# A two-block transformer on one core: one projection ahead of each out-projection, and the next norm's pieces in another order

## Chip, cores and metric

The kernel runs on one core of one Trainium2 chip. The time is that of the device in microseconds (us). The profile shows one execution; its matmul ends are modelled.

## What is computed

Input x has 2 x 1024 tokens of 128 channels, all in float32. Each of two layers is pre-norm:

```
x = x + attention0(layernorm(x))   # 32 query heads on 16 key/value heads of 64, ALiBi, causal, out-projection
x = x + ffn0(layernorm(x))         # 384 hidden, silu(gate) * up, integer weights scaled by 1/127
x = x + attention1(layernorm(x))   # 16 heads of 64, causal, out-projection and bias
x = x + moe(layernorm(x))          # 8 experts, top 2; an expert over capacity is dropped
```

layernorm subtracts the mean and divides by sqrt(variance + 1e-5), without weights. With these inputs no expert stays under its capacity, so that of the last layer only the gating is executed.

## The kernel before

There are five stages, each a block in which every engine has its own instruction list; a block ends when all engines are through: `begin` (first norm, V of layer 0), `loop` for attention 0, `middle` (feed-forward 0, norm, V of layer 1), `loop` for attention 1, and `mixture` (gating). Synchronisation is by semaphores that are awaited by count.

**The attention loop.** A unit is a pair of heads of one batch; layer 0 has 32 units, layer 1 has 16. A unit has eight steps t = 0 to 7, one for each tile of 128 queries, and step t has t + 1 key tiles, so that its rows grow from 128 to 1024 columns. At global step s the engines work on several query tiles at once, in an order written out by hand:

- TensorE (`tensor`): transposes of the probabilities of e = s - 3 (`turn`, L511; two 64-column halves per tile, and two chunks c = 0 and 1 where there are more than four key tiles), `scores` of s (L484, three products of split operands), `turn` of chunk 1, the out-projection `out(q)` (L541, eight 128-column passes) if one is due, the projections due (`project`, L454 to L456, three 512-column fp32r matmuls each), then probabilities times values (`values`, L528).
- ScalarE (`scalar`): copies half of each transposed chunk (`move`, L597), Exp of both heads (L588), rounds each projection (L579), copies the finished attention output O (L622) for the out-projection.
- VectorE (`vector`): reciprocal of the row sums (`recip`, L686), subtraction that gives a projection's low part (L654), the other half of the transposed chunks (L677), bias and maximum (`most`, L666), and the out-projection's addition to x (`add`, L695). A step begins with `recip(s - 2)` and the split of the last step's first projection; `add` stands near its end, ahead of the split of the second.
- GpSimd (`gpsimd`): multiplies the probabilities by the reciprocal (L407), one instruction per head, and TensorE's `turn` waits for each.

Projections are due at t = 0 (Kh1 and Qh1 of the running unit, into the upper halves of S[0] and S[1]) and at t = 2 (Kh0 and Qh0 of the next unit, same places). An out-projection covers four query tiles: q odd falls on t = 0, q even on t = 2, so each is beside two projections. Its result goes to the next bank of a ring of three (`core.ring`); `wait_free` lets it write when the fill three places back was emptied. At t = 0 and 2 that is the first half of chunk 0, which ScalarE's L597 empties. At t = 0 to 2 the second half of chunk 1 uses a spare half of S instead of the ring.

**The tail.** Steps late = s - n = 0 to 9 finish the last query tiles, and the next norm's first three groups of four token tiles (G, G + 1, G + 2) are spread into them by `norm_scalar` and `norm_vector`. A group goes through: `stats` (VectorE: sum and negative mean, L124, L125), `square` (ScalarE: four squares with sums, L162), `variance` (VectorE, L131), `root` (ScalarE: Sqrt, L170), `scale` (VectorE: reciprocal and one correction, L137 to L141), `apply` (GpSimd, L148, in the order G, G + 1, G + 2), `turn` (TensorE, L189), `round` (ScalarE, L176) and `rest` (VectorE, L155). The out-projections of the tail fall on late = 0, 2 and 8 and have no projections beside them; after the last one TensorE turns G + 1 and G + 2. In loop 0 `norm_scalar` also makes ScalarE load Silu's table for the next stage (L642).

Of the kernel before, what the change touches and what calls it, by code (L numbers as in the profile page):

```python
# [29 lines left out]
LANES = 4  # L30
# [31 lines left out]
def wait(eng, sem, value):  # L62

    if isinstance(value, int) and value <= 0:
        return
    eng.wait_ge(sem, value)
# [142 lines left out]
class Attention:  # L209
# [224 lines left out]
    def tensor(self, pe):  # L434
        nc, core, n = self.core.nc, self.core, self.n

        def project(u, m):
            p, b, k = u // BATCH, u % BATCH, (u // BATCH) % 2
            part, half = 1 - m % 2, m // 2
            tok = slice(b * SEQ + half * 512, b * SEQ + (half + 1) * 512)  # L440
            if m == 0:
                wait(pe, self.w_ready, p + 1)
            if half == 0:
                wait(pe, self.split_lo, self.split_count(u, m) - 2 + 1)
            elif u > 0:
                wait(pe, self.maxed, 2 * (QT * u - 1) + m % 2 + 1)
            else:
                wait(pe, self.split_lo, self.split_count(u, m) - 2 + 1)
            if m != 2:
                e = (QT * (u - 1) - 2, QT * (u - 1) - 1, None, QT * u - 3)[m]  # L450
                if e >= 0:
                    self.wait_emptied(pe, self.fill["turn", e, 1, 1])
            out = core.S[m % 2][:, 512:1024]
            nc.tensor.matmul(out, self.w_hi[k][:, part, :], self.xh[:, tok], start=True, stop=False)  # L454
            nc.tensor.matmul(out, self.w_lo[k][:, part, :], self.xh[:, tok], start=False, stop=False)
            nc.tensor.matmul(out, self.w_hi[k][:, part, :], self.xl[:, tok], start=False, stop=True)\  # L456
                .then_inc(self.projects, 1)

        def scores(s):
            u, t = s // QT, s % QT  # L460
            if t % 4 == 0:
                wait(pe, self.split_lo, self.split_count(u, 1 if t == 0 else 3) + 1)
            products = []
            for c in self.chunks(s):
                k0, k1 = c * 512, min((c + 1) * 512, (t + 1) * P)
                kh, kl = self.split_of(u, 2 * c)
                qh, ql = (q[:, t % 4 * P:(t % 4 + 1) * P] for q in self.split_of(u, 1 + 2 * (t // 4)))
                products += [(c, i, q, k, k0, k1) for i, (q, k) in enumerate(((qh, kh), (qh, kl), (ql, kh)))]
            if t == 4 and u == self.units - 1:
                for e in (s - 6, s - 5):  # L470
                    self.wait_emptied(pe, self.fill["turn", e, 1, 1])
            lead = 3 if t >= 5 else 0
            for j in range(len(products) + lead):
                for h in range(2):
                    i = j - lead * h
                    if not 0 <= i < len(products):
                        continue
                    c, part, q, k, k0, k1 = products[i]
                    if part == 0:
                        wait(pe, self.maxed, 2 * (s - 1) + h + 1)  # L480
                        if t == 4 and c == 1 and h == 0 and u + 1 < self.units:
                            wait(pe, self.split_lo, self.split_count(u + 1, 1) + 1)
                    rows = slice(h * D, (h + 1) * D)
                    mm = nc.tensor.matmul(core.S[h][:, k0:k1], q[rows, :], k[rows, 0:k1 - k0],  # L484
                                          start=(part == 0), stop=(part == 2))
                    if i == len(products) - 1:
                        mm.then_inc(self.scored, 1)

        def wait_spare(s):

            u, t = s // QT, s % QT
            if t == 0:
                wait(pe, self.maxed, 2 * s)
            elif u < self.units:
                wait(pe, self.split_lo, self.split_count(u, 1 + t) + 1)

        def turn(e, c):


            rs = [self.fill["turn", e, c, half] for half in range(2)]  # L500
            tiles = range(4 * c, min(4 * c + 4, e % QT + 1))
            for h in range(2):
                wait(pe, self.normed, 2 * e + h + 1)
                for k in tiles:
                    for half in range(2):
                        if h == 0 and k == tiles[0]:
                            self.wait_free(pe, rs[half])
                            if half == 1 and c == 1 and e % QT >= 5:
                                wait_spare(e + LAG)
                        rows, col = slice(half * D, (half + 1) * D), (h * len(tiles) + k - tiles[0]) * D  # L510
                        mm = nc.tensor.transpose(self.bank(rs[half])[:, col:col + D],  # L511
                                                 self.prob[h][e % 4][rows, k * P:(k + 1) * P], core.ident[rows, rows])
                        if h == 1 and k == tiles[-1]:
                            mm.then_inc(self.filled, 1)
# [18 lines left out]
        def out(q):  # L533
            p = q // 2 // BATCH
            wait(pe, self.o_copied, q + 1)
            if q % 4 == 0:
                wait(pe, self.w_o_loaded[p % 2], 16 * (p // 2 + 1))
            r = self.fill["out", q]
            self.wait_free(pe, r)
            for k in range(4):  # L540
                mm = nc.tensor.matmul(self.bank(r)[:, k * C:(k + 1) * C], self.o_sb[q % 2][:, k * P:(k + 1) * P],  # L541
                                      self.w_o[p % 2][:], start=True, stop=True)
            mm.then_inc(self.filled, 1)
# [3 lines left out]
        for s in self.steps():  # L547
            e = s - LAG
            turns = self.chunks(e)
            if 0 in turns:  # L550
                turn(e, 0)
            if s < n:
                scores(s)
            if 1 in turns:
                turn(e, 1)
            if (q := self.outed(s)) is not None:
                out(q)
            for pj in self.projected(s):
                project(*pj)
            q, tiles = self.values_due(s)  # L560
            for k in tiles:
                values(q, k)
            if self.ffn is not None and 3 <= s <= 5:
                self.ffn.turn(pe, s - 3)
            if s == n + 6:
                self.norm.turn(pe, self.group)
# [60 lines left out]
    def norm_scalar(self, act, late):  # L627


        norm, G = self.norm, self.group  # L630
        if -4 <= late < 0:
            norm.square(act, G, range(late + 4, late + 5))
        if late == 2:
            norm.square(act, G + 1)
        if late == 3:
            norm.root(act, G)
            norm.root(act, G + 1)
            norm.square(act, G + 2)
        if late == 4:
            norm.root(act, G + 2)  # L640
            if self.ffn is not None:
                self.core.nc.scalar.activation(norm.first_use[:], self.core.ones_row[:, 0:1], ACT.Silu)  # L642
        if late == 6:
            norm.round(act, G)

# [71 lines left out]
    def norm_vector(self, dve, late):  # L719
        norm, G = self.norm, self.group  # L720
        if late == 0:
            norm.variance(dve, G)
        for g in {-5: (0,), 2: (1, 2)}.get(late, ()):
            wait(dve, self.dve_moved, self.emptied[self.fill["out", self.n // 4 - 4 + g]][1])
            norm.stats(dve, G + g)
        if late == 3:
            norm.scale(dve, G)
            norm.variance(dve, G + 1)
            norm.scale(dve, G + 1)
        if late == 4:  # L730
            norm.variance(dve, G + 2)
            norm.scale(dve, G + 2)
        if late == 6 and G // 4 < 3:
            norm.rest(dve, G)
# [751 lines left out]
```

## Time and profile before

| | |
|---|---|
| median of three runs | 1454.29 us (1450.84 to 1455.58) |
| profiled execution, its own time | 1454.91 us |
| its span, first to last instruction | 1453.1 us |
| mean granted TensorE clock | 0.993 of full |
| busy in the span | TensorE 97%, VectorE 77%, ScalarE 74%, GpSimd 44% |

Times in a timeline are counted from the span's start. A matmul's busy time includes the modelled drain of the array, so that neighbours overlap: 0.22 us for a 64-column transpose of which a new one starts every 0.06 us.

### The profile page before, as it was taken

The page shows a single profiled execution, that of the slowest core. Times are in us where ns is not written, and L with a number is a line of the kernel's source. Part 1 is how long each engine was busy: PE and PEld are TensorE (multiplying, and loading weights), DVE is VectorE, ACT ScalarE, POOL GpSimd, SP SyncE. Part 2 cuts the span into 40 slices and gives each one's busy share as a digit, 9 for nine tenths or more (in the row PEclk, how much of TensorE's full clock was granted, in tenths as well). Part 3 has the DMA queues.
Part 4 walks back from the last instruction along what each step waited for, and adds up shares of the span by engine and source line. Part 5 has one row for each costly group of instructions (what it writes and reads, how often), then busy time and mean ns, then how long its engine had stood idle before and what let it go on. Part 6 is the DMA issues. An engine that isn't in the chain of part 4 may idle for free. (4 is left out here: it accounts for less than half of the span.)

```text
span 1453.1 us, 39320 instructions
## 1 busy us (share of the span) xinstructions
PE 1408.4 (97%) x14538; PEld 969.9 (67%) x14538; DVE 1125.5 (77%) x3001; ACT 1080.8 (74%) x2623; POOL 636.6 (44%) x924
## 2 busy tenths in 40 slices
PE   8999999999999999999999999898999999999997
PEld 7666766766766766766766766576667667667665
DVE  6777887877877877877877878567778778778784
ACT  5877777777777777777777777567777777777774
POOL 2444444444444544544544544443444444444442
PEclk9999999999999999999999999999999999999998
DMA  2000000000000000000000000100000000000001
GB/s 55 21 2 7 7 2 7 7 2 7 8 2 7 7 2 7 8 2 7 7 2 7 5 2 2 28 0 5 2 7 7 2 7 7 2 7 4 2 2 30
DMA packets 19581, 11.05 MB, mean 8 GB/s; under 512 B 7864, under 2 KB 19136, under 8 KB 19392
## 3 DMA queue, kind: packets, MB, share of 16 engines
q1 hardware_dynamic: 19392, 8.53, 2.2%
q8 instruction: 118, 1.93, 0.5%
q14 instruction: 71, 0.58, 0.1%
HBM read 7.48 MB, written 1.05 MB: 6 GB/s over the span
## 5 line engine op out<-in xcount | busy, mean ns | idle before, releaser
L407 POOL TENSOR_SCALAR a_prob<-a_prob,a_recip 128x128 f32<-128x128 f32 (+7 forms) x768 | 564.4, 747 | 716.9 <-DVE a_recip L686 716.9
L588 ACT ACTIVATE a_prob<-a_prob,a_neg_max 128x128 f32<-128x128 f32 (+7 forms) x768 | 595.1, 775 | 141.9 <-DVE a_neg_max L666 135.6
L666 DVE CUSTOM_DVE_ANT_0 a_prob<-scores,att_rel 128x128 f32<-128x128 f32 (+7 forms) x768 | 549.8, 753 | 121.1 <-PE scores L484 120.8
L528 PE MATMUL O<-a_PT,att_V 128*64 128x512 f32 (+3 forms) x2304 | 433.8, 498 | 0.0
L511 PEld LDWEIGHTS TP<-ident,a_prob 64*128 64x128 f32 x4040 | 245.8, 138 | 135.9 <-issue 127.8
L511 PE MATMUL TP<-ident,a_prob 64*128 64x64 f32 x4040 | 305.1, 229 | 1.0 <-POOL a_prob L407 0.7
L484 PE MATMUL scores<-a_Kh,a_Qh 64*128 64x512 f32 (+3 forms) x1152 | 287.3, 393 | 4.6 <-DVE a_Ql L654 2.8
L484 PE MATMUL scores<-a_Kl,a_Qh 64*128 64x512 f32 (+3 forms) x1152 | 256.8, 345 | 0.0
L597 ACT ACTIVATE a_PT<-TP 128x128 f32<-128x128 f32 (+3 forms) x382 | 186.7, 489 | 88.7 <-PE TP L511 49.0
L484 PE MATMUL scores<-a_Kh,a_Ql 64*128 64x512 f32 (+3 forms) x1152 | 251.9, 344 | 0.0
L528 PEld LDWEIGHTS O<-a_PT,att_V 128*64 128x64 f32 x2304 | 140.3, 136 | 161.2 <-issue 114.4
L511 PEld LDWEIGHTS PJ<-ident,a_prob 64*128 64x128 f32 x2008 | 154.8, 138 | 66.6 <-issue 61.5
L677 DVE COPY a_PT<-TP 128x512 f32<-128x512 f32 (+3 forms) x290 | 160.8, 554 | 46.4 <-PE TP L511 43.1
L511 PE MATMUL PJ<-ident,a_prob 64*128 64x64 f32 x2008 | 193.0, 229 | 0.6 <-POOL a_prob L407 0.6
L484 PEld LDWEIGHTS scores<-a_Kh,a_Qh 64*128 64x128 f32 x1152 | 157.0, 189 | 17.1 <-DVE a_Ql L654 3.7
L484 PEld LDWEIGHTS scores<-a_Kh,a_Ql 64*128 64x128 f32 x1152 | 159.3, 185 | 10.7
L484 PEld LDWEIGHTS scores<-a_Kl,a_Qh 64*128 64x128 f32 x1152 | 159.6, 186 | 5.1
L588 ACT ACTIVATION_READ_ACCUMULATOR a_prob<-a_prob,a_neg_max 128x1 f32 x768 | 149.5, 195 | 0.0
L597 ACT ACTIVATE a_PT<-PJ 128x512 f32<-128x512 f32 (+3 forms) x194 | 94.7, 488 | 42.3 <-PE TP L511 34.6
L654 DVE TENSOR_TENSOR a_Kl<-scores,a_Kh 128x512 fp32r<-128x512 f32 x96 | 66.4, 691 | 58.5 <-ACT a_Kh L579 58.5
L677 DVE COPY a_PT<-PJ 128x512 f32<-128x512 f32 (+3 forms) x142 | 77.9, 549 | 21.7 <-PE PJ L511 18.8
L541 PE MATMUL TP<-att_w_o,a_o_sb 128*128 128x128 f32 x520 | 74.8, 288 | 12.4 <-ACT a_PT L597 5.8
(125 smaller groups left out, 1597.2 us busy)
## 6 DMA issues: line engine op xcount, KB each, us to landing
x<-L_attn_inputs SPq DMA_DIRECT2D x4, 256.0 KB, 4.9
att_raw<-L_attn_W_qkv SPq DMA_DIRECT2D x16, 64.0 KB, 2.0
att_raw<-L_attn_W_qkv SPq DMA_DIRECT2D x32, 32.0 KB, 2.0
att_w_o<-L_attn_W_out SPq DMA_DIRECT2D x16, 64.0 KB, 1.8
out<-x SPq DMA_DIRECT2D x1, 1024.0 KB, 5.1
a_wv<-L_attn_W_qkv SPq DMA_DIRECT2D x1, 512.0 KB, 6.2
a_wv<-L_attn_Wv SPq DMA_DIRECT2D x1, 512.0 KB, 3.7
att_raw<-L_attn_Wq SPq DMA_DIRECT2D x8, 64.0 KB, 2.0
```

The costliest lines, as they stand in the source:

```text
L407: nc.gpsimd.tensor_scalar(p, p, self.recip[:, h, e % 4:e % 4 + 1], 0.0, ALU.mult, ALU.add)\
L484: mm = nc.tensor.matmul(core.S[h][:, k0:k1], q[rows, :], k[rows, 0:k1 - k0], start=(part == 0), stop=(part == 2))
L511: mm = nc.tensor.transpose(self.bank(rs[half])[:, col:col + D], self.prob[h][e % 4][rows, k * P:(k + 1) * P], core.ident[rows, rows])
L528: mm = nc.tensor.matmul(core.O[h * D:(h + 1) * D, lo:512], self.V[:, b * QT + k, j * D:(j + 1) * D], self.PT[g][:, h, k, lo:512], start=(k ...
L541: mm = nc.tensor.matmul(self.bank(r)[:, k * C:(k + 1) * C], self.o_sb[q % 2][:, k * P:(k + 1) * P], self.w_o[p % 2][:], start=True, stop=True)
L588: nc.scalar.activation(p[:, 0:nk], p[:, 0:nk], ACT.Exp, bias=self.neg_max[:, h, e % 4:e % 4 + 1], scale=-1.0, accum_out=self.row_sum[:, h, ...
L597: nc.scalar.activation(self.PT[t // 4][:, :, 4 * c:4 * c + nk, q0:q0 + D], self.bank(r)[:, 0:2 * nk * D].rearrange("p (h k q) -> p h k q", ...
L654: nc.vector.tensor_tensor(lo[:], core.S[m % 2][:, 512:1024], hi[:].bitcast(F32), ALU.subtract)\
L666: nc.vector.tensor_tensor_reduce(out=self.prob[h][s % 4][:, 0:nk], in0=core.S[h][:, 0:nk], in1=self.rel[:, SEQ - nk:SEQ], scale=-slope / 8 ...
L677: nc.vector.tensor_copy(self.PT[t // 4][:, :, 4 * c:4 * c + nk, q0:q0 + D], self.bank(r)[:, 0:2 * nk * D].rearrange("p (h k q) -> p h k q" ...
```

## The change

On TensorE the first of the two projections of a step goes ahead of the out-projection, and the second stays behind it. The other engines' order in the loop's steps stays. In the tail, the sums of G + 1 are taken one step earlier (late = 1), with two of its four squares; its variance comes at late = 2, ahead of the sums of G + 2; the roots of G and G + 1, the squares of G + 2 and its root all follow in ScalarE's late = 2, and VectorE's late = 3 holds all three `scale`. Silu's table is loaded at late = 6, behind the copy of O and the `round` of G.

```diff
             if 1 in turns:
                 turn(e, 1)
+            for pj in self.projected(s)[:1]:
+                project(*pj)
             if (q := self.outed(s)) is not None:
                 out(q)
-            for pj in self.projected(s):
+            for pj in self.projected(s)[1:]:
                 project(*pj)
...
         if -4 <= late < 0:
             norm.square(act, G, range(late + 4, late + 5))
+        if late == 1:
+            norm.square(act, G + 1, range(0, 2))
         if late == 2:
-            norm.square(act, G + 1)
-        if late == 3:
+            norm.square(act, G + 1, range(2, LANES))
             norm.root(act, G)
             norm.root(act, G + 1)
             norm.square(act, G + 2)
-        if late == 4:
             norm.root(act, G + 2)
+        if late == 6:
+            norm.round(act, G)
             if self.ffn is not None:
                 self.core.nc.scalar.activation(norm.first_use[:], self.core.ones_row[:, 0:1], ACT.Silu)
-        if late == 6:
-            norm.round(act, G)
...
         if late == 0:
             norm.variance(dve, G)
-        for g in {-5: (0,), 2: (1, 2)}.get(late, ()):
+        if late == 2:
+            norm.variance(dve, G + 1)
+        for g in {-5: (0,), 1: (1,), 2: (2,)}.get(late, ()):
             wait(dve, self.dve_moved, self.emptied[self.fill["out", self.n // 4 - 4 + g]][1])
             norm.stats(dve, G + g)
         if late == 3:
             norm.scale(dve, G)
-            norm.variance(dve, G + 1)
             norm.scale(dve, G + 1)
-        if late == 4:
             norm.variance(dve, G + 2)
             norm.scale(dve, G + 2)
```

## Rows read from the trace of the kernel before

**Rows 1.** The page: busy time, share of the span and instructions of each engine.

```profile
PE 1408.4 (97%) x14538; PEld 969.9 (67%) x14538; DVE 1125.5 (77%) x3001; ACT 1080.8 (74%) x2623; POOL 636.6 (44%) x924
```

**Rows 2.** Timeline of PE at the first out-projection: start, duration, instruction, count, idle before.

```profile
69.64 0.22 PE L511 MATMUL scores<-ident,a_prob 64*128 64x64 f32 x1
69.80 1.15 PE L541 MATMUL TP<-att_w_o,a_o_sb 128*128 128x128 f32 x8
70.71 0.47 PE L454 MATMUL scores<-norm_xh,att_w_hi 128*128 128x512 f32 x1
```

**Rows 3.** Timeline of PE, t = 0 of a unit in mid loop.

```profile
417.99 0.28 PE L511 MATMUL scores<-ident,a_prob 64*128 64x64 f32 x2
...
419.27 0.48 PE L454 MATMUL scores<-norm_xh,att_w_hi 128*128 128x512 f32 x1
```

**Rows 4.** Timeline of PE and PEld, t = 2 of the same unit.

```profile
423.31 0.14 PEld L511 LDWEIGHTS PJ<-ident,a_prob 64*128 64x128 f32 x1
...
424.64 0.22 PE L511 MATMUL scores<-ident,a_prob 64*128 64x64 f32 x1
425.04 1.13 PE L541 MATMUL PJ<-att_w_o,a_o_sb 128*128 128x128 f32 x8 [0.17 <-ACT a_PT L597]
425.92 0.48 PE L454 MATMUL scores<-norm_xh,att_w_hi 128*128 128x512 f32 x1
```

**Rows 5.** Timeline of PE, end of loop 0.

```profile
923.27 0.66 PE L189 MATMUL scores<-ident,norm_xn 128*128 128x128 f32 x4 [1.88 <-POOL norm_xn L148]
925.96 2.08 PE L541 MATMUL TP<-att_w_o,a_o_sb 128*128 128x128 f32 x8 [2.03 <-ACT a_o_sb L622]
...
928.68 1.06 PE L189 MATMUL PJ<-ident,norm_xn 128*128 128x128 f32 x4
```

**Rows 6.** Timeline of DVE, POOL and ACT, t = 0 to 2 of the unit.

```profile
419.55 0.69 DVE L695 TENSOR_TENSOR x<-TP,x 128x512 f32<-128x512 f32 x1 [0.43 <-PE TP L541]
...
420.41 2.22 POOL L407 TENSOR_SCALAR a_prob<-a_prob,a_recip 128x1024 f32<-128x1024 f32 x2 [0.64 <-DVE a_recip L686]
...
424.28 0.61 ACT L597 ACTIVATE a_PT<-PJ 128x512 f32<-128x512 f32 x1
```

**Rows 7.** Timeline of PE where kinds of matmul meet elsewhere: loop 0's start, `middle`.

```profile
63.46 0.22 PE L511 MATMUL scores<-ident,a_prob 64*128 64x64 f32 x1
63.61 0.50 PE L454 MATMUL scores<-norm_xh,att_w_hi 128*128 128x512 f32 x1
...
937.10 0.39 PE L1071 MATMUL scores<-norm_xl,ffn_w_T 128*128 128x512 f32 x1
937.34 1.16 PE L1079 MATMUL O<-ffn_w_T,mid_h 128*128 128x128 f32 x9
```

**Rows 8.** Timeline of DVE, ACT and POOL, end of loop 0.

```profile
913.82 0.69 DVE L677 COPY a_PT<-TP 128x512 f32<-128x512 f32 x1 [1.70 <-PE TP L511]
...
918.88 1.28 ACT L170 ACT_TABLE_LOAD   x1
...
921.49 3.44 POOL L148 TENSOR_SCALAR norm_xn<-x,norm_neg_mean,norm_rstd 128x128 f32<-128x128 f32 x8 [8.26 <-DVE norm_rstd L141]
...
923.93 1.28 ACT L642 ACT_TABLE_LOAD   x1
...
925.33 0.57 ACT L622 ACTIVATE a_o_sb<-O 128x512 f32<-128x512 f32 x1
```

**Rows 9.** Busy time by stretch: PE, PEld, DVE, ACT, POOL, granted clock, DMA.

```profile
925.90:930.00 4.10, 3.78 (x16) 3.38 (x16) 1.38 (x2) 0.48 (x2) 1.27 (x3) 0.50 0.00 0
...
1440.30:1443.00 2.70, 2.70 (x14) 2.70 (x15) 1.64 (x8) 0.10 (x1) 0.00 (x0) 0.50 0.43 125
```

**Rows 10.** Timeline of PE and DVE, end of loop 1 and `mixture`.

```profile
1435.50 1.09 PE L189 MATMUL TP<-ident,norm_xn 128*128 128x128 f32 x4 [0.52 <-POOL norm_xn L148]
...
1440.96 1.11 DVE L148 TENSOR_SCALAR norm_xn<-x,norm_neg_mean,norm_rstd 128x128 f32<-128x128 f32 x4
...
1442.90 0.91 PE L189 MATMUL TP<-ident,norm_xn 128*128 128x128 f32 x4
```

## The prediction

> **What bounds the kernel.** I read the page first: over the whole span TensorE's matmuls are 97% busy, VectorE 77%, ScalarE 74%, GpSimd 44% [rows 1]. The reader is to see that nothing but TensorE can set the time of the two long loops, so that only its own waits count there, and that these are at most some tens of microseconds. The waits by line and the timeline then say where they are. TensorE's matmuls are in order, so I looked at what stands between one kind and the next. Ahead of nearly every out-projection (L541) there is a wait on ScalarE's copy L597: the third fill back of the ring of banks must be empty before the out-projection may write. The first one of the kernel does not wait, and gives the clean length: from the end of the last transpose (69.64 + 0.22 = 69.86) to the first projection matmul behind it (70.71), 0.85 us [rows 2]. At step t = 0 of a unit the same stretch is 418.27 to 419.27, 1.00 us [rows 3]; at t = 2 it is 424.86 to 425.92, 1.06 us [rows 4]. So a wait of 0.15 us stands at t = 0 and one of 0.21 us at t = 2, although little or none of it is shown as idle, since modelled ends of transposes cover 0.07 us of it. Last I read the two loop tails, where TensorE does stand still: 1.88 us before the next norm's first transposes and 2.03 us before the last out-projection [rows 5].
>
> **Part 1, a projection between the transposes and the out-projection.** In the order of before, the out-projection and both projections stand together. The first projection needs nothing recent: at t = 0 it writes S[0]'s upper half, free since VectorE's pass over the step before, at t = 2 the same half, emptied a step earlier. It takes three matmuls of 0.24 us, with 0.1 more for whatever comes first after transposes. Behind it ScalarE's copy is long done: at t = 2 it ends at 424.28 + 0.61 = 424.89 [rows 6], and the out-projection would come at about 424.8 + 0.8 = 425.6. The waits are gone, if the new neighbours cost nothing. The trace has both: a projection after transposes starts 0.07 us before their modelled end, as the unstalled out-projection does (63.46 + 0.22 against 63.61), and a 512-column fp32r matmul is followed by the first 128-column fp32 one after 0.24 us (937.10 to 937.34), its ordinary interval [rows 7]. Back to the projection, the out-projection's seam is the one of before. So I charge nothing for the changed order. The other bound is that each of the 88 extra seams costs the 0.09 us by which a projection's first matmul is longer than its others (0.48 against the 0.39 of a later one [rows 3, 7]): 7.9 us.
>
> Count: 48 units, of which the first of each loop has its clean out-projection at t = 2; projections stand beside 44 out-projections at t = 0 and 42 stalled ones at t = 2. 44 x 0.15 + 42 x 0.21 = 15.4 us. The unit shown has one of the shorter waits at t = 0 (over the units they differ by 0.03 us), so I take 16.5.
>
> What comes later? At t = 0 the first projection ends about 1 us earlier, by the out-projection and the wait, which ScalarE (still in a long Exp) can use only in part; the out-projection ends later by one projection less the saved wait, 3 x 0.235 - 0.15 = 0.55 us. VectorE's add L695 waits for it and holds the queue: next behind it is the reciprocal L686 (started 0.60 us after the add), and GpSimd's two passes over 1024 columns wait for that, 420.41 to 422.63. TensorE loads the second head's weights from that result at 423.31, a slack of 0.68 us; a released wait ends 0.06 us after its releaser (L622 at 925.33 + 0.57 = 925.90, L541 at 925.96 [rows 5, 8]), leaving 0.62 [rows 4, 6]. GpSimd comes 0.55 later and TensorE 0.15 earlier: 0.70 wanted, 0.62 there, so a new stall of 0.08 us in each of 44 units, 3.5 us. Its bounds are 0 and 0.2 us (0.12 more if the add comes one VectorE instruction later), 0 to 8.8 us. VectorE was idle 0.43 us before that add [rows 6], and the split of the first projection behind it waited for ScalarE anyway, so nothing else of that queue grows. At t = 2 the add is 0.4 us later, and GpSimd's pass then is short and needed two steps on. The second projection waits for VectorE's move of the same step, and stays third in line. Part 1: 16.5 - 3.5 = 13.0 us less.
>
> **Part 2, the tail of loop 0.** The group G+1 gets its sums (stats) a step earlier, where VectorE was idle 1.70 us until 913.82 [rows 8]; they take about 0.95 us. Two of its four squares (0.39 us each) then end at about 913.8, just as ScalarE's copy of late = 2 is due: hidden, at most 0.1 us late. Before, all four stood right ahead of the Sqrt table load of 918.88 [rows 8], waiting for the sums; now the other two follow the last copies and end at about 915.65. The table load, 1.28 us, starts there, so both roots end at about 917.2, VectorE's scale of G begins at 917.2, and GpSimd's first apply 1.1 us later at 918.3 instead of 921.49: 3.2 us earlier. G+2's squares wait for its sums until 917.3 and end at 918.9; its scale, three small steps and a root behind G+1's, ends at about 921.2. GpSimd's three groups take 3.44 / 2 = 1.72 us each, so they end at 920.0, 921.7 and 923.5. TensorE finishes the values at 923.27 - 1.88 = 921.39 [rows 5] and turns G at once. Silu's load, 1.28 us, no longer stands before the copy of O (L622 at 925.33 [rows 8]): the copy runs 921.45 to 922.05, the last out-projection 922.1 to 923.0, G+1 turns at 923.1, G+2 at 923.55, when its apply is just done, and TensorE ends at 924.2. Before, the last turn ended at 928.68 + 1.06 = 929.74 [rows 5]. Loop 0's tail: 5.5 us less. ScalarE rounds G at 922.0 to 922.6, loads Silu's table to 923.9 and is done at 924.0, inside the same end.
>
> Here two pages bear on it. ScalarE's load at 923.93 and the one small activation behind it let the next copy start 1.40 us later, so a load costs 1.28 us and no more [rows 8]. The Trainium skill, ScalarE: Activation LUTs, section What ACT_TABLE_LOAD costs, adds a drain of about 1.38 us to every switch; by it the sum would be 1.3 us smaller. TensorE's granted clock was 0.50 from 925.9 to 930.0, after the 1.88 us and the 2.03 us of idleness, and its matmuls took twice as long, 2.08 us for the eight of 925.96 against 1.15 [rows 2, 5, 9]. With these two gaps gone I expect the 2.4 GHz level to last into the next stage, worth 0.4 us at its first matmuls. The Trainium skill, TensorE: Matmul & The Clock Gate, Part 1, says that activity is what releases the throttled default, and the rows agree.
>
> **Part 3, the tail of loop 1.** Same steps, without Silu, shifted by 508.2 us: the last turn would end at 1432.4 instead of 1435.50 + 1.09 = 1436.59 [rows 10], 4.2 us less. The gating stage behind it ran at 1.2 GHz until 1443 [rows 9], and its filler matmuls held up the last turn (1442.90, when its input was ready at 1440.96 + 1.11 = 1442.07 [rows 10]). At 2.4 GHz the filler is done early: 0.8 us, and up to 0.6 more in the transposes and logits; if the clock falls again while TensorE waits there, 0.4 us is lost. I take 1.0, between 0.4 and 1.4.
>
> **Sum.** 13.0 + 5.5 + 0.4 + 4.2 + 1.0 = 24.1 us from the profiled execution's 1454.9 (span 1453.1), which is 0.6 above the median of the three runs: 1430.8, or 1430.2 against the median. I say 1430.
>
> **Rivals.**
> - A, the forecast: 1423 to 1437, chance 0.65.
> - B, the loops give only half: each new seam costs its 0.09 us (7.9 us), or GpSimd's stall its 0.2 (5.3 more). For it: the first fp32r matmul after another kind is always longer. Against: the plain interval of L1071 to L1079 [rows 7]. 1430 + 7.9 = 1438, both together 1443. Chance 0.18.
> - C, TensorE's gain in the loops is taken up wholly by ScalarE or VectorE, which are without idle time for some 4 us from t = 1 on; only the tails count: 1430 + 13 = 1443. Against: both wait for TensorE again in each of the steps from t = 3. Chance 0.07.
> - D, slower: VectorE's add, now behind a projection, holds the reciprocal so long that GpSimd's wide passes bound each unit at the second head's transposes. Everything gained per unit (0.38 us, and 0.25 from the tails) would be used up by a stall of 0.63, that is when the reciprocal comes 1.1 us later instead of 0.55. At 1.2 us it would be 0.73 x 44 = 32 us against 16.5 + 11.1: 1459. Only a place behind both projections would do that. Chance 0.04.
> - E, the tails do not do what is said: ScalarE becomes the last engine of the tail through a drain behind the table load, and the transposes wait for other inputs: 1432 with the drain alone, 1441 with none of the tails' 11.1 us. Chance 0.06.
>
> The likeliest one's range is 1423 to 1437. With B's most, 8 in 10 lie in 1424 to 1441. A measurement can tell about 0.3% (4.4 us) here; A, B, C and E all lie beyond it, save their ends: faster 0.91, same 0.05, slower 0.04.
>
> **What would show it.** After transposes, L454 at once, then L541 without an ACT releaser at both places; each unit about 0.30 us shorter; a small wait of L511 on GpSimd at t = 2; L695's idle time at t = 0 up from 0.43 to about 1.0 us. In the tail, GpSimd's apply 3 us earlier after the end of the projections, L189 without idle time, L622 before the Silu load, a granted clock of 1.00 through the boundary. I am wrong if the seam of the projection and the out-projection costs, or if GpSimd's pass is reached earlier than its slack says.

## The result, and the profile after

The changed kernel takes 1430.6 us (median of 4 runs, 1429.74 to 1432.16) against 1454.88 us before (4 runs, 1450.84 to 1455.58): a ratio of 0.984, 95% interval 0.982 to 0.986, or 24.3 us less. The forecast was 1430, range 1424 to 1441. The profiled execution took 1430.9 us, its span 1429.0 us, at a mean granted clock of 0.998. The page's row of the engines stands against [rows 1]:

```profile
PE 1403.7 (98%) x14538; PEld 970.2 (68%) x14538; DVE 1119.4 (78%) x3001; ACT 1071.8 (75%) x2623; POOL 639.9 (45%) x924
```

The same instructions in a shorter span. Of the 24 us, 19.3 were idle time of TensorE's row and 4.7 counted as busy, as matmuls at the lower clock and waits covered by modelled ends do; this row doesn't split them. So the comparison has to be made by stages. In this table a stage ends where TensorE issues the next one's first matmul; loop 0 alone is counted from its first transposes (L511, at 47.74 us before and 48.04 after). "Its units" is the stretch from the second out-projection of a loop to the last but one ahead of its tail (58 and 26 intervals, two to a unit, so 29 and 13 units), and "its tail" starts with the last out-projection ahead of late = 0. All from the timelines of PE, in us:

| | loop 0 | its units | its tail | `middle` | loop 1 | its units | its tail | `mixture` to the end | span |
|---|---|---|---|---|---|---|---|---|---|
| before | 882.33 | 792.36 | 40.55 | 54.38 | 452.46 | 355.17 | 39.22 | 16.16 | 1453.06 |
| after | 867.60 | 783.00 | 35.35 | 53.77 | 444.23 | 350.99 | 35.34 | 15.42 | 1429.05 |
| difference | -14.73 | -9.36 | -5.20 | -0.61 | -8.23 | -4.18 | -3.88 | -0.74 | -24.0 |
| forecast | -14.4 | -8.9 | -5.5 | -0.4 | -8.3 | -4.1 | -4.2 | -1.0 | -24.1 |

The forecast for the units is that of all 44 units with two seams, of which these stretches hold 42. The start of the kernel, the same program in both, was 0.30 us longer this time. A median unit takes 27.00 us, 27.32 before.

**The loop.** The waits by line (engine, what waited, for whom: us in total, times, longest) show what is left of TensorE's wait for ScalarE's copy. Before, `TP L541` and `PJ L541` waited for it 31 and 17 times. Now there are only the two out-projections without projections in each tail:

```profile
PE TP L541 <- ACT a_PT L599: 0.9, 2, 0.5
PE PJ L541 <- ACT a_PT L599: 0.9, 2, 0.5
```

The timeline of PE at t = 0 and t = 2 of the unit of [rows 3, 4]:

```profile
414.45 0.22 PE L511 MATMUL scores<-ident,a_prob 64*128 64x64 f32 x1
414.61 0.50 PE L454 MATMUL scores<-norm_xh,att_w_hi 128*128 128x512 f32 x1
...
415.18 0.40 PE L456 MATMUL scores<-norm_xl,att_w_hi 128*128 128x512 f32 x1
415.41 1.05 PE L541 MATMUL TP<-att_w_o,a_o_sb 128*128 128x128 f32 x8
416.22 0.48 PE L454 MATMUL scores<-norm_xh,att_w_hi 128*128 128x512 f32 x1
...
420.96 0.22 PE L511 MATMUL scores<-ident,a_prob 64*128 64x64 f32 x1
421.11 0.50 PE L454 MATMUL scores<-norm_xh,att_w_hi 128*128 128x512 f32 x1
```

The last transpose ends at 414.67. From there to the second projection is 1.55 us: three matmuls of a projection, then the out-projection. The unstalled order had 0.85 for the out-projection [rows 2] and 3 x 0.235 = 0.70 for the projection; the sum is the same 1.55. The new seam, L456 to L541, is 0.23 us, an ordinary interval, and it is so at all 88 places (0.232 to 0.235 us). The price per seam that rival B names is not there.

**What came in its place.** VectorE, GpSimd and PEld (the weight loads) of the same unit:

```profile
416.50 0.69 DVE L697 TENSOR_TENSOR x<-TP,x 128x512 f32<-128x512 f32 x1 [0.97 <-PE TP L541]
417.11 0.16 DVE L688 RECIPROCAL a_recip<-a_row_sum 128x2 f32<-128x2 f32 x1
...
417.36 2.23 POOL L407 TENSOR_SCALAR a_prob<-a_prob,a_recip 128x1024 f32<-128x1024 f32 x2 [1.18 <-DVE a_recip L688]
...
419.50 0.14 PEld L511 LDWEIGHTS PJ<-ident,a_prob 64*128 64x128 f32 x1
...
419.64 0.13 PEld L511 LDWEIGHTS PJ<-ident,a_prob 64*128 64x128 f32 x1
```

The add's idle time is 0.97 us where 1.0 was forecast (0.43 before, [rows 6]). GpSimd is done at 417.36 + 2.23 = 419.59. The loads come every 0.06 us, the last of the first head at 419.50, so the next was due at 419.56; it comes at 419.64, 0.05 after GpSimd's end. That is a stall of 0.07 to 0.08 us, and PE's own row has no gap there that would name it.

**The tail of loop 0.** The timelines of all engines, in order of time, against [rows 5, 8]:

```profile
901.78 2.22 POOL L407 TENSOR_SCALAR a_prob<-a_prob,a_recip 128x1024 f32<-128x1024 f32 x2 [0.86 <-DVE a_recip L688]
...
903.52 0.50 DVE L125 TENSOR_SCALAR norm_neg_mean<-norm_sum 128x4 f32<-128x4 f32 x1
...
904.46 0.39 ACT L162 ACTIVATE norm_square_of<-x,norm_neg_mean 128x128 f32<-128x128 f32 x1
...
904.84 0.57 ACT L599 ACTIVATE a_PT<-PJ 128x512 f32<-128x512 f32 x1
...
905.56 1.13 PE L541 MATMUL PJ<-att_w_o,a_o_sb 128*128 128x128 f32 x8 [0.54 <-ACT a_PT L599]
906.62 5.81 PE L528 MATMUL O<-a_PT,att_V 128*64 128x512 f32 x32
...
906.68 1.28 ACT L170 ACT_TABLE_LOAD   x1
...
909.32 5.21 POOL L148 TENSOR_SCALAR norm_xn<-x,norm_neg_mean,norm_rstd 128x128 f32<-128x128 f32 x12 [5.32 <-DVE norm_rstd L141]
...
912.36 0.66 PE L189 MATMUL scores<-ident,norm_xn 128*128 128x128 f32 x4
913.12 1.16 PE L541 MATMUL TP<-att_w_o,a_o_sb 128*128 128x128 f32 x8
...
913.67 1.28 ACT L646 ACT_TABLE_LOAD   x1
...
914.68 0.63 PE L189 MATMUL PJ<-ident,norm_xn 128*128 128x128 f32 x4
...
914.96 0.20 ACT L646 ACTIVATE norm_first_use<-ones_row 1x1 f32<-1x1 f32 x1
```

No row shows idle time any more before the three turns (L189) or the last out-projection, where it was 1.88 and 2.03 us. The out-projection's eight passes take 1.16 us, not 2.08. One wait has grown: the out-projection of late = 2 waits 0.54 us for a copy that two squares hold up. The same place in the timeline of PE of the kernel before had 0.27:

```profile
914.53 1.13 PE L541 MATMUL PJ<-att_w_o,a_o_sb 128*128 128x128 f32 x8 [0.27 <-ACT a_PT L597]
915.59 5.81 PE L528 MATMUL O<-a_PT,att_V 128*64 128x512 f32 x32
```

**The tail of loop 1**, PE and DVE, against [rows 10]:

```profile
1415.41 1.51 PE L861 MATMUL O<-ident 128*128 128x128 f32 x12
...
1417.69 1.11 DVE L148 TENSOR_SCALAR norm_xn<-x,norm_neg_mean,norm_rstd 128x128 f32<-128x128 f32 x4
...
1418.86 0.66 PE L189 MATMUL TP<-ident,norm_xn 128*128 128x128 f32 x4 [1.94 <-DVE norm_xn L148]
```

The filler is done early now, at 1416.9, and the turn of the last group waits for its input alone (1417.69 + 1.11 = 1418.80). Busy time by stretch, with the columns of [rows 9]:

```profile
882.00:916.00 34.00, 32.07 (x310) 19.49 (x308) 24.86 (x69) 25.50 (x68) 16.70 (x27) 1.00 0.00 1
...
1420.80:1424.20 3.40, 3.40 (x19) 3.40 (x19) 2.35 (x9) 0.96 (x2) 0.00 (x0) 0.50 0.02 5
```

The 2.4 GHz level holds through loop 0's boundary; in the gating stage the clock still falls to 1.2 GHz at 1420.8, for 3.4 us (and again at 1427.7, when TensorE has no work left).

### The profile page after: what moved, and what is told of

It is laid out like the page before. It is cut to its first block and busy times, and to the rows that moved or that the text cites. A ratio compares the mean times of both kernels' runs of the same rounds, so it can differ in the third digit from the quotient of the medians.

```text
span 1429.0 us, 39320 instructions
## 1 busy us (share of the span) xinstructions
PE 1403.7 (98%) x14538; PEld 970.2 (68%) x14538; DVE 1119.4 (78%) x3001; ACT 1071.8 (75%) x2623; POOL 639.9 (45%) x924
## 3 DMA queue, kind: packets, MB, share of 16 engines
HBM read 7.48 MB, written 1.05 MB: 6 GB/s over the span
## 5 line engine op out<-in xcount | busy, mean ns | idle before, releaser
L511 PEld LDWEIGHTS TP<-ident,a_prob 64*128 64x128 f32 x4040 | 249.2, 138 | 135.3 <-issue 127.7
L511 PE MATMUL TP<-ident,a_prob 64*128 64x64 f32 x4040 | 308.2, 230 | 1.0 <-POOL a_prob L407 0.7
L599 ACT ACTIVATE a_PT<-TP 128x128 f32<-128x128 f32 (+3 forms) x382 | 187.2, 490 | 104.6 <-PE TP L511 51.8
L511 PEld LDWEIGHTS PJ<-ident,a_prob 64*128 64x128 f32 x2008 | 157.0, 138 | 66.2 <-issue 61.4
L511 PE MATMUL PJ<-ident,a_prob 64*128 64x64 f32 x2008 | 195.2, 230 | 0.7 <-POOL a_prob L407 0.6
L599 ACT ACTIVATE a_PT<-PJ 128x512 f32<-128x512 f32 (+3 forms) x194 | 95.0, 490 | 49.6 <-PE TP L511 47.2
L454 PE MATMUL scores<-norm_xh,att_w_hi 128*128 128x512 f32 x192 | 93.1, 485 | 2.4 <-PEq L1017 1.1
L697 DVE TENSOR_TENSOR x<-TP,x 128x512 f32<-128x512 f32 x65 | 45.0, 692 | 46.8 <-PE TP L541 46.8
```

Source lines behind the costliest of these rows:

```text
L599: nc.scalar.activation(self.PT[t // 4][:, :, 4 * c:4 * c + nk, q0:q0 + D], self.bank(r)[:, 0:2 * nk * D].rearrange("p (h k q) -> p h k q", ...
L697: nc.vector.tensor_tensor(x, self.bank(r).rearrange("p (n c) -> p n c", c=C), x, ALU.add)\
```

## The experiments

Stage times of the experiments are taken as in the table above. A ratio is to the kernel before, on the same chip.

**1. The order alone, and the tails alone.** The first has only the three changed lines in TensorE's loop, the second everything else.

```diff
+            for pj in self.projected(s)[:1]:
+                project(*pj)
             if (q := self.outed(s)) is not None:
                 out(q)
-            for pj in self.projected(s):
+            for pj in self.projected(s)[1:]:
                 project(*pj)
```

> Only the loops' new order of projection and out-projection, the tails as before. Theory A (the forecast's steps hold and are independent): a unit takes 27.0 us instead of 27.3, 44 units give 13 to 14 us, so a span of about 1439.5 us and ratio 0.991 to before; the tails show the same 1.88 and 2.03 us of idle TensorE as before. Rival C (ScalarE or VectorE take the loops' gain back and the tails alone made the kernel faster): span about 1453, ratio 1.000.

> Only the new tails, the loops' order as before. Theory A: units of 27.3 us as before, the whole gain of 10 to 11 us in the last 25 us of each loop and in the stages right behind them: span about 1443, ratio 0.993. Rival E (the tails gave little and the loops nearly all): span 1450 or more.

Order alone: 1439.07 us, ratio 0.9893 [0.9877, 0.991]; unit 26.98, loop 0's tail 40.56, units 782.35 and 350.71, so 10.0 and 4.5 us less there and nothing in loop 0's tail. Tails alone: 1445.08 us, ratio 0.9937 [0.992, 0.9953]; unit 27.32, tails 35.32 and 35.31, `middle` 53.78. By these medians the order gives 15.5 us and the tails 9.5, and neither needs the other. In the spans (1437.13 and 1442.37) the two gains add up to 2.6 us more than the change gave. Of this 1.1 is the last stage (15.34 and 15.14 us against 16.16), whose time goes by where the clock falls (see "The clock" below), and 0.9 the units of the first kernel, which came out 0.65 and 0.28 us shorter than those of the whole change; why is not shown.

**2. Only t = 2 reordered.**

```diff
-            for pj in self.projected(s)[:1]:
+            ahead = 0 if s % QT == 0 else 1
+            for pj in self.projected(s)[:ahead]:
```

> The changed kernel with the order of before at t = 0 (out-projection ahead of both projections), so that only t = 2 has the new order. Theory A: the wait of 0.15 to 0.19 us at t = 0 comes back, and the wait on GpSimd at t = 2 (0.07 to 0.08 us) goes, as the add is no longer late: the unit is 27.32 - 0.22 = 27.1 us, 0.10 above the changed kernel's 27.00, so 44 x 0.10 = 4.4 us more, span 1433.5. Rival: the stalls at t = 0 and t = 2 are coupled through ScalarE, and the early one at t = 0 is what makes t = 2 late: a unit of 27.2 or more, span 1438.

1436.1 us, ratio 0.988 [0.9863, 0.9896], unit 27.10. A unit gains 0.22 us from t = 2, the wait's 0.21, and t = 0 adds another 0.10: its wait of 0.15 to 0.18 less the stall of 0.07 which it causes.

**3. The reciprocal ahead of the add.** The stall is put down to the reciprocal L688 behind the add L697. Here VectorE takes the reciprocal of the next step just before the add where an out-projection falls on t = 0, and leaves it out at the next step's start.

```diff
         for s in self.steps():
-            if 0 <= s - 2 < n:
+            if 0 <= s - 2 < n and not early(s - 1):
                 recip(s - 2)
...
+            if early(s):
+                recip(s - 1)
             if (q := self.outed(s)) is not None:
                 add(q)
```

> The changed kernel with VectorE's reciprocal ahead of the add at t = 0, so that it no longer waits for the out-projection. Theory A: GpSimd's wide passes start 1.2 us earlier, the wait of about 0.08 us at the second head's transposes goes, 44 x 0.08 = 3.5 us in the loops, and in each tail, where TensorE waits for the same passes, up to 0.8 us: span 1424 to 1425.5. Rival: TensorE is then bound elsewhere in the unit at once and the unit stays 27.0 us: span 1427.5 to 1429.

1429.1 us, ratio 0.9822 [0.9805, 0.9838]; the span, 1427.4 us, is longer than was expected. The unit is 26.93 us, 0.07 shorter. DVE in mid loop, then in the tail, and PE in the tail:

```profile
414.72 0.17 DVE L688 RECIPROCAL a_recip<-a_row_sum 128x2 f32<-128x2 f32 x1 [0.28 <-ACT a_prob L590]
415.38 0.69 DVE L697 TENSOR_TENSOR x<-TP,x 128x512 f32<-128x512 f32 x1 [0.50 <-PE TP L541]
...
899.20 0.66 DVE L131 TENSOR_SCALAR norm_var<-norm_squares 128x4 f32<-128x4 f32 x1
...
903.24 1.13 PE L541 MATMUL PJ<-att_w_o,a_o_sb 128*128 128x128 f32 x8 [1.27 <-ACT a_PT L599]
```

So the stall is GpSimd's, and it came from VectorE's queue. The loops' units are 1.9 and 0.9 us shorter, but the tails only 0.1: with GpSimd earlier the transposes are earlier, and the copy behind the two squares is now what TensorE waits for, 1.27 us instead of 0.54. And `mixture` took 17.06 us, 10.3 of them at a granted clock of 0.50, where after had 15.42 with 3.4.

**4. Both projections ahead at t = 0**, to see where rival D begins: the reciprocal comes about 1.25 us later than in the order of before.

```diff
-            for pj in self.projected(s)[:1]:
+            ahead = 2 if s % QT == 0 else 1
+            for pj in self.projected(s)[:ahead]:
```

> The changed kernel with both projections ahead of the out-projection at t = 0 (t = 2 as changed). The out-projection, VectorE's add behind it and the reciprocal behind that come 0.70 us later. Theory A (with its rival D as the mechanism): GpSimd's two wide passes end 0.7 us later and TensorE waits that much more at the second head's transposes of t = 2, 44 times: 31 us more, span 1460 to 1464, slower than before. Rival: the small wait seen there has another cause, or the reciprocal is not held by the add: span 1429 to 1435.

1477.01 us, ratio 1.0152 [1.0135, 1.0169], the only slower kernel. A unit costs 1.07 us more than after's, not the 0.70 that GpSimd alone would give. The waits by line, then PEld and DVE in mid loop:

```profile
PEld scores L454 <- DVE a_neg_max L669: 23.8, 46, 0.6
...
PEld scores L511 <- DVE a_Kl L657: 20.5, 46, 0.5
```

```profile
428.44 0.19 PEld L454 LDWEIGHTS scores<-norm_xh,att_w_hi 128*128 128x128 f32 x1 [0.51 <-DVE a_neg_max L669]
...
430.34 0.69 DVE L698 TENSOR_TENSOR x<-TP,x 128x512 f32<-128x512 f32 x1 [2.01 <-PE TP L541]
...
431.02 0.67 DVE L657 TENSOR_TENSOR a_Kl<-scores,a_Kh 128x512 fp32r<-128x512 f32 x1
...
431.75 0.14 PEld L511 LDWEIGHTS scores<-ident,a_prob 64*128 64x128 f32 x1 [0.46 <-DVE a_Kl L657]
...
433.49 0.13 PEld L511 LDWEIGHTS PJ<-ident,a_prob 64*128 64x128 f32 x1
```

Three things become late, in this order. The second projection reaches its half of S before VectorE's move of the same step has emptied it: the view names L669, which ended at 427.99, but the program makes this projection wait for the move L680 too, and that one ended at 428.33. Then the turn at t = 1 finds the spare half of S still held by the split L657, queued behind the add. Last comes GpSimd, with a load at 433.49 that was due at 433.30. PEld runs ahead of PE, so its idle time overstates the first two; in PE's intervals the three cost 0.27 (427.97 to 428.48 where 0.24 is usual), 0.5 and 0.19. Less the 0.07 of after that is 0.9 of the 1.07; the rest I did not locate. The two earlier waits hid most of what GpSimd would have cost (0.19 us of the 0.70).

**5. Silu's load where it was**, behind the last root, with everything else as in after; **and its counterpart**, the kernel before with only the load moved behind the copy of O and the `round`.

```diff
             norm.root(act, G + 2)
-        if late == 6:
-            norm.round(act, G)
             if self.ffn is not None:
                 self.core.nc.scalar.activation(norm.first_use[:], self.core.ones_row[:, 0:1], ACT.Silu)
+        if late == 6:
+            norm.round(act, G)
```

> The changed kernel with Silu's table loaded where it was relative to the root of G + 2 (right behind it, ahead of the copy of O). My forecast charged the load's 1.28 us to the last out-projection. Theory A (it stood in the way): the copy of O and loop 0's end come up to 1.3 us later, tail of 35.3 becomes 36.6 us. Rival B (since the squares are early, ScalarE is idle 1.93 us ahead of that copy, and the load fits): tail of loop 0 unchanged at 35.3, ScalarE done earlier.

> The kernel before with one part of the change: Silu's table loaded at late = 6 behind the copy of O and the round. Theory A (with the old order of the norm's pieces the load does stand in the way of the copy: L622 at 925.33, right behind it): the copy and the last out-projection come 1.3 us earlier, TensorE's end is then set by the apply of G + 2, and loop 0's tail is 1.2 to 1.4 us shorter, 39.2 instead of 40.55 us. Rival (the load is worth nothing with either order, as in e5): 40.5 us.

The first: 1429.63 us in one run, loop 0's tail 35.31 against 35.35. ScalarE:

```profile
909.47 1.28 ACT L644 ACT_TABLE_LOAD   x1
...
911.39 0.60 ACT L624 ACTIVATE a_o_sb<-O 128x512 f32<-128x512 f32 x1 [0.43 <-PE O L528]
```

The load fits into time in which ScalarE waits for O anyway, and 0.43 us of idleness is left. In the new order the load's place is worth nothing. In the old order it is worth 1.9 us in the tail, more than the 1.2 to 1.4 expected: 1452.08 us in one run, tail 38.63 instead of 40.55, PE as follows.

```profile
922.59 0.66 PE L189 MATMUL scores<-ident,norm_xn 128*128 128x128 f32 x4 [1.89 <-POOL norm_xn L148]
923.53 1.16 PE L541 MATMUL TP<-att_w_o,a_o_sb 128*128 128x128 f32 x8 [0.28 <-ACT a_o_sb L622]
...
926.49 0.63 PE L189 MATMUL PJ<-ident,norm_xn 128*128 128x128 f32 x4 [1.37 <-POOL norm_xn L148]
```

The 2.03 us before the out-projection become 0.28, and 1.37 of the 1.75 come back as a wait of the last turn for GpSimd. The rest of the 1.9 is the clock: the out-projection takes 1.16 us, not 2.08, and the turns 0.60, not 1.06. The 2.4 GHz level lasts until 928.0 and is missing after that, so that `middle` gives 0.87 back, and 1.05 of the 1.9 are kept.

**6. One square instead of two at late = 1.** TensorE's 0.54 us at late = 2 are put down to the two squares.

```diff
         if late == 1:
-            norm.square(act, G + 1, range(0, 2))
+            norm.square(act, G + 1, range(0, 1))
         if late == 2:
-            norm.square(act, G + 1, range(2, LANES))
+            norm.square(act, G + 1, range(1, LANES))
```

> The changed kernel with one square of G + 1 at late = 1 and three at late = 2, instead of two and two. Theory A (the out-projection of late = 2 waits 0.54 instead of 0.27 us because ScalarE's second square holds the copy L599, VectorE's small L125 having taken 0.50 us beside GpSimd's wide pass): that wait is back at 0.27, the values end 0.27 us earlier, and as GpSimd's applies come only 0.1 us later the tail is 0.0 to 0.2 us shorter. Rival: the copy waits for TensorE's transposes and nothing changes there (0.54).

1432.29 us in one run. PE in the tail of loop 0:

```profile
904.75 1.13 PE L541 MATMUL PJ<-att_w_o,a_o_sb 128*128 128x128 f32 x8 [0.27 <-ACT a_PT L599]
...
914.25 0.63 PE L189 MATMUL PJ<-ident,norm_xn 128*128 128x128 f32 x4 [0.34 <-DVE x L697]
```

The wait is 0.27 again, so the second square cost the other 0.27. But the tail is 35.46, 0.1 longer: the squares left for later push the roots, GpSimd's apply starts 3.08 us after the values' matmuls (908.89 - 905.81) instead of 2.70, and ends at 914.10, later than the last turn wants it (the row names the add, but that had been done for 7 us). What is saved at one end is wanted at the other: the end of the tail goes by GpSimd's apply, and not by the wait at late = 2.

**7. More filler in the gating stage**, 26 matmuls instead of 12, to see if the clock then holds.

```diff
-KEEP = 12
+KEEP = 26
```

> The changed kernel with 26 instead of 12 filler transposes of TensorE in the gating stage; they fill the 1.94 us in which it waits for the last group. Theory A (the granted clock falls to half there because TensorE stands still): the clock stays at 1.00 through the last transposes and logits, the stage takes 15.4 - 0.6 = 14.8 us, the whole 0.5 to 1 us less. Rival (the filler holds up the last transposes, or the clock falls anyway): 15.4 us or more.

1431.53 us, ratio 0.9849 [0.9832, 0.9865]: no gain. PE, and busy time by stretch:

```profile
1415.43 4.70 PE L861 MATMUL O<-ident 128*128 128x128 f32 x26
1419.97 0.60 PE L189 MATMUL TP<-ident,norm_xn 128*128 128x128 f32 x4
```

```profile
1415.90:1419.30 3.40, 3.40 (x19) 3.40 (x18) 2.12 (x10) 1.01 (x4) 0.00 (x0) 0.50 0.69 198
```

The granted clock was 0.50 from 1415.9 to 1419.3, although TensorE had been idle for only 0.43 us of the 5 us before. The filler, now slow, held the turn until 1419.97, 1.1 us later than in after, and the stage took 16.14 us. This fall says nothing of the 14 added matmuls: it comes half a microsecond into the filler, when the first 12 were not yet through (in after they end at 1416.9), and the changed kernel with its 12 fell at 1416.0 in its second profile (experiment 8). So the run shows that more filler brings no gain here and holds up the turn; whether it would prevent a later fall, like the one at 1420.8, stays open.

**8. The changed kernel without its two flaws.** On top of experiment 3: all four squares of G + 1 at late = 2, and VectorE instead of GpSimd applies G + 2, so that the last group is ready earlier and pays for the later squares. The last of VectorE's four tiles waits until GpSimd has applied G + 1 (`behind`; that edit of `apply` is not shown).

```diff
-        for g in range(3):
+        for g in range(2):
             self.norm.apply(pool, self.group + g)
...
-        if late == 1:
-            norm.square(act, G + 1, range(0, 2))
         if late == 2:
-            norm.square(act, G + 1, range(2, LANES))
+            norm.square(act, G + 1)
...
             norm.scale(dve, G + 2)
+            norm.apply(dve, G + 2, behind=G + 2)
```

> A version that should beat both: the reciprocal ahead of the add at t = 0 (as in e7), all four squares of G + 1 behind the last two copies at late = 2 (e7's out-projection of late = 2 waited 1.27 us for a copy that stood behind two squares), and the apply of G + 2 on VectorE (its last tile waits for GpSimd's G + 1), so that GpSimd has two groups instead of three. Theory A: unit 26.93 us; in each tail the out-projection of late = 2 comes 0.9 us earlier and the last group is ready with it, tail of 34.4 us instead of 35.3: span about 1424 with the gating stage at 15.4. Rival (VectorE's and GpSimd's applies slow each other, so that the last group is as late as before): tail of 35.3, span 1425.8 or more.

> The changed kernel unedited, for a ratio against e9 on the same chip. All theories: the stages of its first profile again, 867.6, 53.8 and 444.2 us, with only the last stage free to differ by its granted clock (15 to 17 us).

1426.81 us (5 runs, 1425.59 to 1427.05), ratio 0.9811 [0.9798, 0.9825]; the changed kernel on the same chip 1432.55 us (4 runs, 1432.19 to 1432.98), ratio 0.9854 [0.9839, 0.9869]. This is the fastest version, 5.7 us under the changed kernel. Tails 34.35 and 34.15 us instead of 35.34. Some 0.7 of the 5.7 us is the clock: in this second profile of the changed kernel loop 1 took 444.92 us, with a granted clock of 0.50 from 982.6 to 986.0. The last stage took 17.03 and 17.04 us in the two. PE, and DVE's part of the apply:

```profile
902.47 1.13 PE L543 MATMUL PJ<-att_w_o,a_o_sb 128*128 128x128 f32 x8 [0.27 <-ACT a_PT L601]
...
909.26 0.66 PE L191 MATMUL scores<-ident,norm_xn 128*128 128x128 f32 x4
...
909.66 1.40 DVE L150 TENSOR_SCALAR norm_xn<-x,norm_neg_mean,norm_rstd 128x128 f32<-128x128 f32 x4
...
911.46 0.60 PE L191 MATMUL PJ<-ident,norm_xn 128*128 128x128 f32 x4
```

All three turns run without a wait, and the 0.27 us at late = 2 is the wait that the kernel before has there too.

## Why the prediction held, and where it did not

**Part 1, the loops: right in mechanism and size.** The waits for L599 are gone at both places, the seams are free, and the new stall on GpSimd is 0.07 us where 0.08 was forecast. Taking only that stall away gives a unit of 26.93 us, 0.39 under before: 16.5 over 44 units is 0.38. The 42 units of the two stretches gained 13.54 us, 0.32 each, where 13.0 over 44 units is 0.30.

**Part 2 and 3, the tails: the path right, one cover wrong.** GpSimd's apply starts 2.70 us after the last 32 value matmuls begin (909.32 - 906.62), where it took 5.90 before (921.49 - 915.59): 3.2 earlier, as forecast. But these matmuls came late themselves. Counted from the tail's start (880.29, and 889.52 before) the apply begins after 29.03 us instead of 31.97, 2.94 earlier, and each tail gained 0.3 us less than forecast (5.20 for 5.5, 3.88 for 4.2). The step that failed is "two of its four squares then end just as ScalarE's copy of late = 2 is due: hidden, at most 0.1 us late". They made it 0.27 us late, as the row with 0.54 and the kernel with one square show. The other squares, the table load and the roots stand behind this copy in ScalarE's queue, and with them the apply came about 0.27 us late, which is nearly the whole 0.3. That it is this way and not TensorE's own wait that costs the tail is read from the rows and from experiment 6, where the wait was gone and the tail no shorter. The squares started late since the negative mean L125, an operation on four columns, took 0.50 us where it takes 0.17 otherwise: it ends at 904.02, GpSimd's wide pass at 904.00. The forecast had no term for VectorE waiting for GpSimd. The Trainium skill, SBUF — State Buffer, section Who interferes with whom, has a rule: VectorE in a two-port mode and GpSimd share one pair of ports, and whoever comes first holds it for the whole instruction. The traces agree here, with 0.50, and in experiment 3, with 0.66 for L131, where four of GpSimd's passes end at 896.65 + 4.28 = 900.93, the last of them takes 1.11 (half of 2.22), so that the third ended at 899.82, and L131 at 899.86. In that experiment GpSimd was done at 900.93, before L125 began at 901.53, and L125 took 0.17 us again. In which mode these small operations ran no row shows.

**Silu's load: a right time for a wrong reason.** The forecast let the copy of O run at 921.45 because the load no longer stood ahead of it. With the earlier squares and roots, the load in its old place is just as free (35.31 against 35.35 us). That part of the change did nothing here; alone it would have been the 1.9 us of experiment 5, less the 0.87 that `middle` gave back. The prediction did not price the two apart. That a load costs its 1.28 us and no drain holds: L646 loads at 913.67 and the activation behind it starts at 914.96, 0.01 us after the load's end; the 1.38 us of the Trainium skill, ScalarE: Activation LUTs, section What ACT_TABLE_LOAD costs, are not in this trace.

**The clock.** At the boundary to `middle` it was worth 0.61 us, 0.4 forecast. For the last stage 1.0 was forecast, 0.74 came; but that term can't be read from one profile. Over these kernels, whose gating stage is the same program save in the one with more filler, it took from 15.1 to 17.3 us: 15.1 to 15.4 where the granted clock was 0.50 for 3.4 us at a time, 17.0 to 17.1 where it was so for 10 us, and 17.26 in the kernel with one square, where it was so from 1414.5 to the end. The changed kernel itself had 15.42 in one profile and 17.03 in another. The forecast also put the fall before the boundary to `middle` behind both of TensorE's gaps; in the kernel before it came at 924.7, inside the second.

**The total.** That the spans differ by 24.0 us where the sum says 24.1 is partly chance. Outside their tails the loops gave 0.9 us more than forecast and `middle` 0.2 more; the tails gave 0.6 less, the last stage 0.3 less, and the start took 0.3 more.

**The rivals.** B and C are refuted by the seams and the units. E's drain isn't there. D names a real limit: one projection more and the kernel is 1.5% slower. But its path was named wrong: not the reciprocal first, but the move and the split which free the halves of S. With the add 1.25 us later the split was 0.5 us late, so by estimate its wait sets in at about 0.75 us, nearer than the 1.1 us at which the rival was to decide, and not far beyond the 0.55 us of the change itself.

**Open.** What decides when the clock falls in the gating stage. It fell at 1415.9 and 1416.0 in two profiles in which TensorE had issued almost without idle time. Between the best and the worst case lie 2 us, more than either tail gained in experiment 8.

## What to carry to other kernels

A wait of 0.2 us that modelled ends hide in part or wholly, so that rows show little or none of it as idle, is worth looking for where a loop repeats it 88 times: compare the same seam where it is unstalled. Moving independent work into it is free as long as every result that the moved-past instruction feeds has slack; list all that is queued behind the consumer (here an add, a reciprocal and a split) and take the smallest slack, not the first one found. When two parts of a change act on the same stall, price each with the other in place as well as alone, or one of them gets credit that it doesn't have.

## What the runs showed of the hardware

- A 4-column VectorE operation beside GpSimd's 1024-column pass took 0.50 and 0.66 us instead of 0.17, ending 0.02 and 0.04 us after the pass did; with the pass over, it took 0.17. VectorE's apply of 4 x 128 columns took 1.40 us where GpSimd's was running for the first part of it, and 1.11 alone.
- A 512-column fp32r matmul followed by a 128-column fp32 one: 0.23 us, no extra. From the last 64-column transpose to a full-array projection: 0.15 to 0.16 us.
- The granted clock fell to 0.50 at 1415.9 (experiment 7), where TensorE had been idle for 0.43 us of the 5 us before. It did not fall across loop 0's boundary in after, where TensorE was idle for 0.44 us between 906.62 and 915.64.
